# Moving a binarised FFN of three groups into the last scanned stage, and re-spacing the scan's steps

## The diff under test

The FFN "z" of group h no longer runs in stage h+1 for all groups. A table `Z_AT` places it: groups 0 and 1 as before, group 2 in stage 6, groups 3, 4, 5 and 6 in stage 7, group 7 in stage 8. Stages 3, 4 and 5 do none; there the first four up products of the next group's experts (`SOON`) take the place that "z" had, and leave the next stage's dense beginning. Stage 7 has its own order (`last_scanned`) with a dense beginning (transposes of "z" of group 3, mix, up products of "z") and its quota goes from 115 to 430, so that its steps are wide. Its FFNs alternate between two sets of hidden tiles and two PSUM banks. The router's four products are spread over the four tiles of expert 6's down products and no longer count as credit, and `hold` takes 1400 and then 900 ns of credit away around the first up products of "r". All quotas are new.

```diff
-        H = {"a": h_pre, "r": h_post, "z": h_post}
+        hidden = lambda k, g: h_pre if k == "a" or odd(k, g) else h_post
 
         scan = [bank(f"scan{i}") for i in range(2)]
         up = [bank(f"up{i}") for i in range(2)]
         down = [bank(f"down{i}") for i in range(2)]
         turn, front = S["turn"], S["front"]
-        MISC = {"a": down[0], "p": down[0], "r": down[1], "z": down[1]}
-        TURN = {"a": down[0], "p": down[0], "r": turn, "z": down[1]}
+        Z_AT = {1: (0,), 2: (1,), 3: (), 4: (), 5: (), 6: (2,), 7: (3, 4, 5, 6), 8: (7,)}
+        LATE = 7
+        SOON = (1, 5, 6, 7)
+        z_before = lambda g: sum(len(Z_AT[i]) for i in range(1, g))
+        r_before = lambda h: next(i for i in Z_AT if h in Z_AT[i])
+        FREE = {3: 3, 4: 4, 6: 5}
+        odd = lambda k, g: k == "z" and g in FREE
+        misc = lambda k, g: down[0] if k == "a" or odd(k, g) else down[1]
+        turn_of = lambda k, g: {"a": down[0], "p": down[0], "r": turn, "z": down[1] if g < 2 else front}[k]
...
+                def hold(ns):
+                    credit[0] -= ns
...
-                def p_router(g):
-                    need("turn3", g)
-                    pe.wait_ge(s_x2T, ONE + g + 1)
-                    for s in range(NB):
-                        ins = nc.tensor.matmul(turn[:, s * EXPERTS:(s + 1) * EXPERTS],
-                                               x2T[g % 2][:, s * 128:(s + 1) * 128], wrouter[:, :],
-                                               start=True, stop=True)
-                        if s == NB - 1:
-                            ins.then_inc(s_logit, 1)
-                        spend(200)
+                def p_router(g, s):
+                    if s == 0:
+                        need("turn3", g)
+                        pe.wait_ge(s_x2T, ONE + g + 1)
+                    ins = nc.tensor.matmul(turn[:, s * EXPERTS:(s + 1) * EXPERTS],
+                                           x2T[g % 2][:, s * 128:(s + 1) * 128], wrouter[:, :],
+                                           start=True, stop=True)
+                    if s == NB - 1:
+                        ins.then_inc(s_logit, 1)
...
-                    if g != 1:
+                    if g not in SOON:
...
+                        e_down(g, e, g + 1 if e == 6 and back else None)
...
+                    pre, post, later = G < GROUPS, h >= 0, Z_AT.get(G - 1, ())
                     if post:
+                        if G + 1 < GROUPS:
+                            hold(1400)
                         p_up("r", h, (0, 1))
+                        hold(900)
...
-                        p_down("r", h, (0, 1, 2))
+                        p_down("r", h, (0, 1, 2) if later else (0, 1))
...
-                        p_turn("z", h)
+                    for of in later:
+                        p_turn("z", of)
...
-                        p_up("z", h)
-                        p_down("z", h, (0, 1))
-                    else:
+                    for of in later:
+                        p_up("z", of)
+                        p_down("z", of, (0, 1))
+                    if post and not later:
+                        e_up(G + 1, 0)
+                        p_down("r", h, (3,))
+                        e_up(G + 1, 1)
...
+                def last_scanned(h, later):
+                    dense[0] = True
+                    p_turn("z", later[0])
+                    p_mix(h)
+                    p_up("z", later[0])
+                    dense[0] = False
+                    p_turn("z", later[1])
+                    p_turn("r", h)
+                    p_down("z", later[0], range(FC))
+                    p_up("r", h)
+                    p_up("z", later[1])
+                    p_down("r", h, range(FC))
+                    p_turn("z", later[2])
+                    p_down("z", later[1], range(FC))
+                    p_up("z", later[2])
+                    p_turn("z", later[3])
+                    p_down("z", later[2], range(FC))
+                    p_up("z", later[3])
+                    p_down("z", later[3], range(FC))
...
+                        last_scanned(h, Z_AT[LATE])
+                    else:
+                        second(G, h)
...
+                def normed(of):
+                    n_stats("z", of, grp(of))
+                    n_norm("z", of, grp(of))
+                def last_scanned(h, later):
+                    n_T("z", later[0])
+                    v_mix(h)
+                    normed(later[1])
+                    n_norm("r", h, mixed)
+                    n_T("r", h)
+                    v_resid(h)
+                    update_bin("z", later[0])
+                    n_T("z", later[1])
+                    normed(later[2])
+                    update_mlp(h)
+                    n_stats("z", later[3], grp(later[3]))
+                    n_T("z", later[2])
+                    update_bin("z", later[1])
+                    n_norm("z", later[3], grp(later[3]))
+                    n_T("z", later[3])
+                    dve.drain()
+                    update_bin("z", later[2])
+                    dve.drain()
+                    update_bin("z", later[3])
...
-QUOTA = {-1: 0.0, 0: 325.0, 1: 455.0, 2: 455.0, 3: 455.0, 4: 455.0, 5: 435.0, 6: 405.0, 7: 115.0, 8: 0.0}
+QUOTA = {-1: 0.0, 0: 395.0, 1: 428.0, 2: 428.0, 3: 385.0, 4: 385.0, 5: 365.0, 6: 385.0, 7: 430.0, 8: 0.0}
```

More of the change, by code:

```diff
@@ L910, in ffn_and_recurrence @@
         for g in range(-1, GROUPS + 1):
[L911 to L916, removed]
+            e, r, a = ("e", g + 2), ("r", g - 1), ("a", g + 1)
+            order = [("e", g + 1, range(EARLY if g + 1 in SOON else 0, CHUNKS))]
+            if g == -1:
+                order += [e + ((0, 1),), a + (range(FC),), e + ((2, 3),)]
+            elif g == LATE:
+                order += [(k, of, range(FC)) for k, of in (("z", 3), r, ("z", 4), ("z", 5), ("z", 6))]
+            else:
+                order += [r + (range(FC),), a + (range(FC),)]
+                order += [("z", of, range(FC)) for of in Z_AT.get(g, ())]
+                if g + 2 in SOON:
+                    order += [e + (range(EARLY),)]
+            for k, of, chunks in order:
                 if 0 <= of < GROUPS:
-                    for c in range(FC):
+                    for c in chunks:
                         USE[k, of, c] = len(USE)
-                if k == "a" and g == -1:
-                    USE["e", 1, 2], USE["e", 1, 3] = len(USE), len(USE) + 1
         issued, needed = {}, {}
@@ L970, in _ @@
                     G, h = g + 1, g - 1
+                    late = Z_AT.get(g, ())
+                    if g == LATE:
+                        rsqrt("z", late[0])
+                        late = late[1:]
                     if h >= 0:
@@ L978, in _ @@
                         rsqrt("a", G)
-                    if h >= 0:
-                        rsqrt("z", h)
+                    for of in late:
+                        rsqrt("z", of)
                     if G + 3 < GROUPS:
@@ L1106, in e_up, with e_down @@
                         up_product("e", g, c, w1[:, c * 128:(c + 1) * 128], x2T[g % 2])
-                def e_down(g, e):
+                def e_down(g, e, routed=None):
                     u = USE["e", g, 2 * e + 1]
@@ L1112, in e_down @@
                     if e == 1 and g >= 2:
-                        pe.wait_ge(s_x["z"], ONE + g - 2)
+                        pe.wait_ge(s_x["r"], ONE + g - 2)
+                        pe.wait_ge(s_x["z"], ONE + z_before(g - 1))
                     for s in range(NB):
@@ L1126, in e_down @@
                             spend(245)
+                        if routed is not None:
+                            p_router(routed, s)
                 def p_turn(k, g):
                     pe.wait_ge(s_xn[k], ONE + g + 1)
-                    turn_tiles(xn[k][g % 2], s_turn[k], TURN[k], ("turn", k, g))
+                    turn_tiles(xn[k][g % 2], s_turn[k], turn_of(k, g), ("turn", k, g))
                 def p_up(k, g, chunks=range(FC)):
@@ L1142, in p_down @@
                             pe.wait_ge(s_add, ONE + EXPERTS * min(g + 3, GROUPS))
+                            pe.wait_ge(s_x["z"], ONE + z_before(g + 1) - (g == GROUPS - 1))
+                        if k == "z" and c == 0:
+                            if odd(k, g):
+                                pe.wait_ge(s_x["z"], ONE + FREE[g])
+                            else:
+                                pe.wait_ge(s_x["r"], ONE + r_before(g))
                         for s in range(NB):
@@ L1146, in p_down @@
                                 pe.wait_ge(s_h, ONE + 2 * u + s // 2 + 1)
-                            ins = nc.tensor.matmul(MISC[k][:, s * 128:(s + 1) * 128],
-                                                   H[k][c][:, s * 128:(s + 1) * 128],
+                            ins = nc.tensor.matmul(misc(k, g)[:, s * 128:(s + 1) * 128],
+                                                   hidden(k, g)[c][:, s * 128:(s + 1) * 128],
```

(85 more changed lines are left out.)

5 lines of the change are left out of this document (1 added, 4 removed).

## The program it belongs to

```python
x = x + 0.5 * L0_ffn(layernorm(x))   # causal attention over the batch axis, then a top-2 mixture of 8 experts
x = x + L0_attn(layernorm(x))        # hierarchical attention, 16 heads
x = x + 0.5 * L0_ffn(layernorm(x))   # the same FFN again
x = x + 0.5 * L1_ffn(layernorm(x))   # binarised FFN "a", 128 -> 512 -> 128, exact gelu
x = x + L1_attn(layernorm(x))        # recurrence, see below
x = x + 0.5 * L1_ffn(layernorm(x))   # binarised FFN "z", the same weights
return x

# recurrence: 1024 steps in order of time, state of 32 for each of 4 batch entries
def step(state, inp):
    xb_t, xd_t = inp
    state = tanh(state @ A.T + xb_t)
    return state, state @ C.T + xd_t
y = layernorm(outs + x) * ln_w + ln_b
y = y + gelu(y @ W1.T + b1) @ W2.T + b2      # MLP "r"
```

## Where the time went without the edit

| | before |
|---|---|
| median of 3 runs | 1801.54 us |
| profiled execution | 1802.14 us, span 1800.4 us |
| mean granted TensorE clock | 0.887 |
| TensorE busy | 1567.8 us (87%) |
| DVE busy | 983.0 us (55%) |
| ScalarE busy | 824.7 us (46%) |
| GpSimd busy | 194.3 us (11%) |
| step products (L1003), matmul records | 240.1 us busy, x1522 |

### Its profile

How to read it: one execution, slowest core, us unless ns; L and a number is a source line. 1 busy time by engine, 2 the same in 40 slices (tenths; PEclk the granted TensorE clock), 3 DMA queues, 4 the chain that set the end, 5 groups by cost and what they waited for, 6 DMA issues and landing times.

```text
span 1800.4 us, 35087 instructions
## 1 busy us (share of the span) xinstructions
PE 1567.8 (87%) x13496; PEld 1253.4 (70%) x13496; DVE 983.0 (55%) x2976; ACT 824.7 (46%) x2353; POOL 194.3 (11%) x319
## 2 busy tenths in 40 slices
PE   4898899686996986987788989999999999999886
PEld 3676667445855856757676668888888889988555
DVE  4679676378788787687663324444444442223102
ACT  2453454274664755655243324445444544344221
POOL 2222121100100101001210110111010100000000
PEclk8999999897997997998799759999999997899557
DMA  7000000000000000000000000000000000000000
GB/s 194 1 1 1 1 1 1 1 1 2 2 1 2 2 2 2 2 2 2 1 1 1 1 0 1 2 7 1 7 1 7 1 7 1 7 1 7 1 7 6
DMA packets 12071, 13.02 MB, mean 7 GB/s; under 512 B 1712, under 2 KB 10704, under 8 KB 11344
## 3 DMA queue, kind: packets, MB, share of 16 engines
q1 hardware_dynamic: 11904, 10.77, 2.3%
HBM read 8.67 MB, written 2.10 MB: 6 GB/s over the span
## 4 chain that ended last, share of the span: by engine, by line
issue 45%; POOL 3%; POOLq 2%; PE 1%; DVE 0%; DVEq 0%
POOL att_big L747 1%; POOL r_root_r L957 0%; POOL r_root_p L957 0%; POOL r_root_a L957 0%; POOLq L956 0%; POOL r_root_z L957 0%; POOLq L738 0%; POOLq L730 0%; PE r_up L1095 0%; PE r_down L1147 0%; POOL r_roots L949 0%; POOLq L734 0%; POOLq L948 0%; POOLq L736 0%; POOLq L732 0%
## 5 line engine op out<-in xcount | busy, mean ns | idle before, releaser
L1297 ACT ACTIVATE r_state<-r_scan 32x4 f32<-32x4 f32 x1024 | 170.5, 167 | 451.3 <-PE r_scan L1003 435.0
L1003 PEld LDWEIGHTS r_scan<-r_state,r_wideA 128*128 128x128 f32 x1522 | 248.6, 196 | 69.8 <-ACT r_state L1297 14.9
L1003 PE MATMUL r_scan<-r_state,r_wideA 128*128 128x4 f32 x1522 | 240.1, 228 | 7.9 <-ACT r_state L1297 7.8
L1496 DVE SCALAR_TENSOR_TENSOR x_all<-r_down,r_weight,x_all 128x128 f32<-128x128 f32 x256 | 72.1, 344 | 249.3 <-PE r_down L1120 249.3
L1120 PE MATMUL r_down<-moe,r_hT 128*128 128x128 f32 x1024 | 196.0, 311 | 0.0
L1095 PE MATMUL r_up<-r_x2T,moe 128*128 128x256 f32 x512 | 159.6, 420 | 5.3 <-ACT r_hT L1369 5.3
L2250 DVE TENSOR_TENSOR att_big<-at_ring,att_big 128x512 f16<-128x512 f32 x192 | 124.2, 686 | 46.2 <-ACT att_big L1902 45.5
L1120 PEld LDWEIGHTS r_down<-moe,r_hT 128*128 128x128 f32 x1024 | 147.4, 201 | 2.2
L331 PEld LDWEIGHTS f_down<-moe,f_hT 128*128 128x128 f32 x1024 | 126.4, 195 | 31.2 <-issue 25.4
L1902 ACT ACTIVATE att_big<-at_ring 128x512 f16<-128x512 f32 x192 | 111.4, 596 | 65.7 <-PE at_ring L2053 63.5
L331 PE MATMUL f_down<-moe,f_hT 128*128 128x128 f32 x1024 | 127.8, 279 | 3.5 <-ACT f_hT L218 3.5
(11 more groups left out here) (340 smaller groups left out, 3119.4 us busy)
## 6 DMA issues: line engine op xcount, KB each, us to landing
x_all<-in_x SPq DMA_DIRECT2D x8, 256.0 KB, 7.6
moe<-in_moe SPq DMA_DIRECT2D x2, 1024.0 KB, 10.0
out<-x_all SPq DMA_DIRECT2D x8, 256.0 KB, 2.3
att_big<-in_att_wq SPq DMA_DIRECT2D x1, 512.0 KB, 6.5
att_big<-in_att_wk SPq DMA_DIRECT2D x1, 512.0 KB, 8.4
att_big<-in_att_wv SPq DMA_DIRECT2D x1, 512.0 KB, 10.3
att_big<-in_att_wo SPq DMA_DIRECT2D x1, 512.0 KB, 10.9
bin<-in_bin SPq DMA_DIRECT2D x2, 256.0 KB, 4.8
```

The costliest lines, as they stand in the source:

```text
L1003: nc.tensor.matmul(at(to, t), weights[:, :], last, start=False, stop=(t == 127), skip_group_check=True).then_inc(s_step, 1)
L1297: nc.scalar.activation(at(state[b][0:STATE, :]), at(scan[b][0:STATE, :]), ACT.Tanh).then_inc(s_tanh, 1)
```

## Expected

The prediction took TensorE to set the time where the change acts, with its clock as second term. It summed 1801.5 - 24 (FFNs) - 13 (last scanned stage) - 16 (clock) + 8 (new falls) to about 1756 us, range 1722 to 1789.

## Timing with the edit

The edit saved 1.7% of the run time.

| | before | after |
|---|---|---|
| median | 1801.58 us (8 runs, 1799.67 to 1802.72) | 1770.99 us (8 runs, 1768.80 to 1772.07) |
| ratio, with its 95% interval | | 0.9828 (0.9818 to 0.9839) |
| profiled execution | 1802.14 us, span 1800.4 us | 1768.99 us, span 1767.2 us |
| mean granted TensorE clock | 0.887 | 0.911 |
| TensorE busy | 1567.8 us | 1540.8 us |

The kernel is 30.6 us faster; 1756 us was forecast, with a range from 1722 to 1789. Where a kernel of the experiments scatters, its mean granted clock differs from one execution to the next (0.829 to 0.882 in the widest case); its spread is given with it.

What follows compares the result with a forecast made beforehand.

Steps and rivals of the forecast that it cites:

- Three FFNs of 7.9 us leave stages that TensorE bounds: minus 24 us.: Full stages: three binarised FFNs, about 7.9 us of TensorE each, move to where the scan leaves TensorE idle; minus 24 us.
- a step to cost 0.2 us: Full stages: a wide step after two down tiles, cadence 0.67 us against 0.47 us for the tiles alone.
- The last scanned stage takes 84 to 85 us at full clock, minus 13 us.: Last scanned stage: dense work, products with steps, bare steps and norm stalls sum to 84 to 85 us against 98.
- forecast 86 and 42: Last scanned stage: some 86 steps among products at 0.2 us (17 us), then 42 bare steps at 0.5 us (21 us).
- The falls of stages 0 and 5 cost 15 and 17 us; I count half of each.: Stages 0 and 5, late in the experts: half-clock falls cost perhaps 15 and up to 17 us; half counted, minus 16 us.
- The reason given for stage 0: Stage 0: spread router, held-back steps and wide steps may keep up the clock, which fell where the router's thin products lie.
- Plus 8 us for new falls.: Stages with smaller quotas (385, 365): thin step products take a larger share, bringing new clock falls; plus 8 us.
- The slower rival: Stages 3 to 5 and last scanned: denser steps bring half-clock falls, 17 us each and 30 us, about 1815 us; slower 0.08.

## Review

### Why the prediction was right in its direction and its range, and where its steps failed

The main cause of the 30.6 us is not the moved FFN but the time that TensorE spends at half clock and the spacing of the steps. With spread router, held-back steps and the new quotas of the first three stages alone, and no FFN moved, the kernel took 1777.1 us against 1801.4: 24 us. In its trace stage 0 fell from 110.0 to 95.6 us and stage 5 from 109.5 to 96.0 us; with the whole change both took 95.5 us. How the 24 us divide among router, hold and quotas was not measured on the kernel before, except that the quota of stage 0 alone made it 6 us slower.

**"Three FFNs of 7.9 us leave stages that TensorE bounds: minus 24 us."** This step failed. Stages 3 to 6 went from 396.6 to 382.5 us, which is the size of the shorter fall in stage 5; stages 3, 4 and 6 stayed at 287 us. At an equal clock these three gained some 9 us (length times clock, 285 to 276), a good third of the forecast, and new falls took it back. Three things stood against it. First, TensorE was busy but, between the thinner steps, no longer the limit. With one down tile between two steps a cycle takes 0.64 us, with two tiles 0.67 us, which fits a step that waits for the tanh of the one before; the busy share hides it, as the ends of matmuls are modelled. The prediction took a step to cost 0.2 us and did not ask how close two steps can stand. 139 more products of 0.233 us in these places, 32 us of work, left the four stages at 376.5 us, 6 us shorter, with a better clock; at an equal clock they cost at most some 8 us. Second, 3.7 us of up products (8 halves of 0.46 us) go from the beginning of stage 4 into stage 3, and likewise from 5 to 4 and 6 to 5; over the four stages this evens out, but stage 3 by itself was never to lose the whole 7.9 us. Third, these products change the gelu table of ScalarE (1.28 us) beside the scan; in stages 3 and 5 a step then waits 0.81 us and the clock falls within 2.5 us (in stage 4 the same wait is not followed so closely by a fall).

**"The last scanned stage takes 84 to 85 us at full clock, minus 13 us."** The direction came out, but barely, and the size was off: it took 96.3 us for 98.0. The count of steps was near (84 wide and 44 bare, forecast 86 and 42) and the bare steps took 23.5 us (1703.2 to 1726.7) for 21. What the sum lacked was the clock: 35 us at half speed. The first fall follows an idle time of TensorE of 2.6 us before the transposes of the second FFN, the second comes while steps run alone. The length of this stage is in part luck: with the extra products in the stages ahead of it and none of its own it took 114.7 us, with the router in one block, which does not touch it, 116.1, and without the hold, which does not act in it, 91.8. Still, it took in three FFNs, some 24 us of products, and became no longer: the idle time of the scan can hold them. The gain was to come from the stages that they left, and those were not bound by them.

**"The falls of stages 0 and 5 cost 15 and 17 us; I count half of each."** Stages 0 and 5 became 14.5 and 14.0 us shorter, nearly the whole of both sizes. The reason given for stage 0 was partly wrong: its quota alone brought it to 96.5 us, with router and hold as before, and 42 us at half clock remained. With 395 for 325 fewer steps stand among the products, so more products are done ahead of the fall (the transposes of "a" start at 1019.8 instead of 1034.5 us), and steps go where TensorE waits anyway. For stage 5 the place was right, the price is open: a fall stood right behind the router's block in the kernel before (41 us), with the quota of stage 0 alone (14 us) and with the whole change but the router in one block (10 us), and none stood there once the router was spread. But the quota of stage 0 alone already made stage 5 11.7 us shorter, and the router in one block made it only 2.8 us longer than in the whole change. That kernel took 1801.3 us, 30 us more than the whole change; 12 us of these lie in stages 1, 3 and 5, behind the router's products, and 20 in the last scanned stage, which has none. Without the hold the kernel took 1820 us at least, with the loss in stages 1, 2 and 4 behind the first up products of "r". With neither it took 1867.5 us at best and 1924 to 1926 us in three of four runs.

**"Plus 8 us for new falls."** For stages 3, 4 and 6 the size was about right: they have 17 us more at half clock, which costs up to 8.5 us. What it left out is the last scanned stage, taken at full clock, with 35 us at half. The slower rival, falls in three stages and in the last, is what came once router and hold were put back, and worse than its 1815 us. That figure does not add up either: 1801.5 less 24, 13 and 16, plus three times 17 and 30 us in place of the 8, make about 1829 us. And 41 us at half clock could cost up to 20 us, not 17, by the prediction's own halving.

By stages the errors close. For stages 3 to 6 the sum had minus 24.5 us (24, half of 17, and 8 back), measured minus 14.1; for stage 0 minus 7.5, measured minus 14.5; for the last scanned stage minus 13, measured minus 1.7; ahead of stage 0 nothing, measured minus 3.1; the rest plus 0.2. Minus 45 forecast, and 10.4 - 7.0 + 11.3 - 3.1 + 0.2 = 11.8 us less gain, give the minus 33.2 us between the two spans. So it is partly luck that the total lies inside the range: the sum counted on 22 us too much in stages 3 to 7, and stage 0 and the stretch ahead of it gave 10 us that it did not expect. Of the 3.1 us ahead of stage 0, some 2 were there without any FFN moved; their cause was not looked into.

On the table loads, the Trainium skill (page "ScalarE: Activation LUTs", section "What ACT_TABLE_LOAD costs") states 1283 ns for the load, and the trace agrees (1.28 us each). It adds a drain of 1380 ns for every switch; here the load starts 0.02 us behind the activation before it (1334.11 + 0.17, then 1334.30) and the next activation 0.01 us behind the load (1334.30 + 1.28, then 1335.59), so the measurement decides, and a switch cost 1.28 us.

On the clock, the Trainium skill (page "TensorE: Matmul & The Clock Gate", section "Why this matters for your kernels") asks to avoid idle gaps of TensorE between bursts of matmuls. The trace of the kernel after agrees in its last scanned stage, where the clock fell 2 us behind an idle time of 2.6 us. The runs show more: falls also followed waits of 0.8 to 0.9 us among thin step products, and the router's products of 8 columns with no idle time listed at all. They are no rule: waits of 0.90 us in stages 2 and 3 of the kernel before had no fall behind them.

### What to carry to other kernels

Before counting removed work as gain, look at how close two links of the serial chain stand in the same stage, and not at the busy share: if a cycle with one product takes 0.64 us and one with two takes 0.67, the second product is nearly free and its removal gives little. Where an engine waits for a serial chain, put wide products over the places where the chain is known to be late (here the table loads) and spread thin products among wide ones; in this kernel taking them back cost at least 49 us for the first and 30 us for the second, of which 20 us came in a stage that neither touches. And measure parts of such a schedule together, stage by stage, as one number changed early moved falls of the clock in stages that had not been touched.

### What the runs showed of the hardware that was not expected

- Stages with more work were shorter: with 139 more products stages 3 to 6 ran at clock 0.98 to 1.00 for 0.93 to 0.97, and took 376.5 us for 382.5.
- One quota in stage 0 shortened stage 5 by 11.7 us and lengthened stage 6 by 28 us (clock 0.72), some 500 us later. The same wait of 0.90 us in stage 6 is followed by a fall there (1594.82) and not in the kernel before (1620.12); what decides was not tried.
- The length of a fall varies much: 14, 41 or 65 us among products that kept TensorE nearly always busy, and from 1596 to 1781 us in the kernel with the quota of stage 0 alone, where TensorE was listed busy for 63.00 of the 63.00 us from 1597 to 1660. Behind one and the same wait of 2.6 us in the last scanned stage the fall took 14 us, and 61 us with the router in one block, and without the hold none came in the next 60 us. What ends a fall stays open.
